# An AdaLN transformer block on one core: a separate home for the second pair's stack, rope tables turned in halves, a later turn of the first maxima, and another order of low parts in units 1, 6 and 7

## The diff under test

The stack of pair 1 gets a buffer of its own at 32 KB, over x tiles that are dead by then; it is loaded in step 12 by SyncE's queue, and its rows of ones are written then. Each rope table is turned and copied in two halves, the second half of the cosines after the first q/k projection and that of the sines after the second. The turn of pair 0's maxima stands at the end of step 14, and VectorE takes it after its rope work; SyncE places it in step 15. In unit 1 the high and low parts of the hidden tile come before those of the weight sums. In units 6 and 7 the sums and low parts of the second sequence's operands are placed anew among VectorE's accumulations.

```diff
--- before.py
+++ after.py
@@ -67,7 +67,7 @@
 MAX_FIRST = {9: 5, 10: 5, 11: 6, 12: 6, 13: 2}
-TURN_FIRST = 14
+TURN_FIRST, EARLY = 14, 12
@@ -208,6 +208,7 @@
         qk = [sb(f"qk{v}", 4 * S, F32R, (112, 64, 80)[v] * KB) for v in range(NV)]
+        qk_early = sb("qk_early", 4 * S, F32R, 32 * KB)
@@ -357,13 +358,17 @@
...
+        def stack(pair):
+
+            return qk_early if pair == 1 else qk[pair % NV]
+
...
                 src = qk_scr[b, gg, :, parts, h:h + 2, :].rearrange("d w u t -> d w (u t)")
-                dst = qk[pair % NV][rows * DH:(rows + 1) * DH, :].bitcast(F32).rearrange("p (w n) -> p w n", w=2)
+                dst = stack(pair)[rows * DH:(rows + 1) * DH, :].bitcast(F32).rearrange("p (w n) -> p w n", w=2)
@@ -449,7 +454,7 @@
...
                 for s in range(2):
-                    sp.dma_start(qk[pair % NV][3 * DH + s:3 * DH + s + 1, 0:2 * S].bitcast(F32),
+                    sp.dma_start(stack(pair)[3 * DH + s:3 * DH + s + 1, 0:2 * S].bitcast(F32),
@@ -472,6 +477,12 @@
...
                     load_x(st + 10)
+                if st == EARLY:
+                    sp.wait_ge(hi_done, NT)
+                    sp.wait_ge(lo_done, low_by_pool(NT - 1))
+                    load_qk(sp, 1)
+                if st == TURN_FIRST + 1:
+                    place_max(0)
@@ -491,8 +502,6 @@
...
                                  ).then_inc(gates_in, 16)
-                if st == TURN_FIRST:
-                    place_max(0)
@@ -600,7 +609,7 @@
...
                 if i in (4, 5):
-                    pe.wait_ge(table_out, 2)
+                    pe.wait_ge(table_out, 2 * (i - 3))
@@ -650,8 +659,8 @@
...
                 q0, c0 = u * S + i * P, (2 + u) * S + k0
-                nc.tensor.matmul(ring_bank(pair, k)[:, 0:width], qk[pair % NV][0:3 * DH, q0:q0 + P],
-                                 qk[pair % NV][0:3 * DH, c0:c0 + width], start=True, stop=True).then_inc(scores, 1)
+                nc.tensor.matmul(ring_bank(pair, k)[:, 0:width], stack(pair)[0:3 * DH, q0:q0 + P],
+                                 stack(pair)[0:3 * DH, c0:c0 + width], start=True, stop=True).then_inc(scores, 1)
@@ -668,8 +677,8 @@
...
                     pe.wait_ge(m_in[pair % NV], 32 * (pair // NV + 1))
-                    pe.wait_ge(k_ones, min(pair, NV - 1) + 1)
-                tile = qk[pair % NV]
+                    pe.wait_ge(k_ones, min(pair, NV) + 1)
+                tile = stack(pair)
@@ -703,11 +712,12 @@
...
             pe.wait_ge(consts, 6)
-            def turn_table(tile, halves):
-                for t in range(NI):
-                    h, t0 = divmod(t, TPC)
+            def turn_table(w, h):
+                tile = (cos_x, sin_x)[w]
+                for t in range(TPC):
+                    x0 = (h * TPC + t) * DH
                     for r in range(4):
-                        inst = nc.tensor.matmul(halves[h][32 * r:32 * (r + 1), t0 * P:(t0 + 1) * P], tile[:, t * DH:(t + 1) * DH],
+                        inst = nc.tensor.matmul(table_halves[w][h][32 * r:32 * (r + 1), t * P:(t + 1) * P], tile[:, x0:x0 + DH],
@@ -720,10 +730,9 @@
...
             pe.wait_ge(mod_done, 1)
-            turn_table(cos_x, table_halves[0])
+            turn_table(0, 0)
             pe.wait_ge(h_done, 1)
-            pe.wait_ge(hv_done, 1)
-            turn_table(sin_x, table_halves[1])
+            turn_table(1, 0)
@@ -739,11 +748,13 @@
...
                     score(*item)
-                if st == TURN_FIRST:
-                    turn_maxima(0)
                 if st == 0:
+                    turn_table(0, 1)
...
                 project_qk(2 * st + 1)
+                if st == 0:
+                    pe.wait_ge(hv_done, 1)
+                    turn_table(1, 1)
@@ -753,10 +764,12 @@
...
                     score(*item)
+                if st == TURN_FIRST:
+                    turn_maxima(0)
...
                 if st in (1, 4):
-                    pe.wait_ge(table_out, 2)
+                    pe.wait_ge(table_out, 4)
@@ -975,11 +988,9 @@
...
-            def take_table(w):
-                act.wait_ge(table_t, w + 1)
-                for h in range(2):
-                    inst = nc.scalar.activation((cos_t, sin_t)[w][:, h * TC:(h + 1) * TC], table_halves[w][h], ACT.Copy)
-                inst.then_inc(table_out, 1)
+            def take_table(w, h):
+                act.wait_ge(table_t, 2 * h + w + 1)
+                nc.scalar.activation((cos_t, sin_t)[w][:, h * TC:(h + 1) * TC], table_halves[w][h], ACT.Copy).then_inc(table_out, 1)
@@ -992,11 +1003,13 @@
...
                 high_h(i)
-            take_table(0)
-            take_table(1)
+            take_table(0, 0)
+            take_table(1, 0)
...
             high_w(2)
+            take_table(0, 1)
+            take_table(1, 1)
@@ -1041,8 +1054,6 @@
...
-            act.wait_ge(qk_mm, NQK)
-            load_qk(act, 1)
@@ -1168,9 +1179,11 @@
...
                     take_first(1, 0)
+                if u:
+                    high_hidden(u - 1, 1)
+                if u == 1:
...
                 if u:
-                    high_hidden(u - 1, 1)
@@ -1390,11 +1403,11 @@
...
                     maxima(*item)
-                if st == TURN_FIRST:
-                    take_maxima(0)
...
                     maxima(*item)
+                if st == TURN_FIRST:
+                    take_maxima(0)
@@ -1530,30 +1543,36 @@
...
                     moments(x_res[:, n * D:(n + 1) * D], n % 2, NT + n + 1)
-                if u == NJ - 2:
-                    sum_x(1, T1)
+                if u == NJ - 1:
...
                     norm2(NI + i)
-                if u:
+                if u == NJ - 1:
                     accumulate(u - 1, 0, 0)
-                    if u == NJ - 1:
-                        low_x(1, B21)
+                    low_x(1, B21)
                     accumulate(u - 1, 0, 1)
-                    if u == NJ - 1:
-                        sum_x(1, T3)
+                    sum_x(1, T3)
                     accumulate(u - 1, 0, 2)
-                    if u == NJ - 1:
-                        sum_x(1, T4)
                     accumulate(u - 1, 0, 3)
-                if u + 1 < NJ:
-                    sum_w(u + 1, 1)
-                if u:
+                    sum_x(1, T4)
+                    accumulate(u - 1, 1, 0)
+                    accumulate(u - 1, 1, 1)
+                    low_x(1, T3)
+                    accumulate(u - 1, 1, 2)
+                    accumulate(u - 1, 1, 3)
+                    low_x(1, T4)
+                elif u:
+                    for t in range(TPC):
+                        accumulate(u - 1, 0, t)
+                    if u + 1 < NJ:
+                        sum_w(u + 1, 1)
...
                         accumulate(u - 1, 1, t)
-                        if u == NJ - 1 and t in (0, 1):
-                            low_x(1, (T3, T4)[t])
+                else:
+                    sum_w(1, 1)
+                if u == NJ - 2:
+                    sum_x(1, T1)
@@ -1593,9 +1612,9 @@
...
-            def ones_rows(v):
-                pool.memset(qk[v][3 * DH:3 * DH + 2, 2 * S:4 * S].bitcast(F32), 1.0).then_inc(k_ones, 1)
-                pool.wait_ge(k_ones, v + 1)
+            def ones_rows(tile, n):
+                pool.memset(tile[3 * DH:3 * DH + 2, 2 * S:4 * S].bitcast(F32), 1.0).then_inc(k_ones, 1)
+                pool.wait_ge(k_ones, n)
@@ -1609,11 +1628,16 @@
...
                     pool.wait_ge(lo_done, low_by_pool(st + 4))
-                    ones_rows(0)
+                    ones_rows(qk[0], 1)
+                if st == EARLY:
+                    pool.wait_ge(hi_done, NT)
+                    pool.wait_ge(lo_done, low_by_pool(NT - 1))
+                    pool.wait_ge(qk_lo_done, 2 * st)
+                    ones_rows(qk_early, 2)
...
             pool.wait_ge(qk_lo_done, NQK)
-            ones_rows(1)
+            ones_rows(qk[1], 3)
@@ -1667,7 +1691,7 @@
...
                     pool.wait_ge(cleared, masked(slot))
-                    ones_rows(2)
+                    ones_rows(qk[2], 4)
@@ -1684,8 +1708,9 @@
...
-            def low_gu(u, m):
-                for k, (first, count, raw) in enumerate(w_pieces(u, m)):
+            def low_gu(u, m, pieces=(0, 1, 2)):
+                for k in pieces:
+                    first, count, raw = w_pieces(u, m)[k]
@@ -1715,7 +1740,11 @@
...
             for u in range(NU):
-                if u:
+                if u == 1:
+                    low_hidden(0, 1)
+                    low_gu(1, 1, (2,))
+                    low_dn(0)
+                elif u:
@@ -1730,7 +1759,7 @@
...
                 if u + 1 < NJ:
-                    low_gu(u + 1, 1)
+                    low_gu(u + 1, 1, (0, 1, 2) if u else (0, 1))
```

## The program it belongs to

```python
mod = (_silu(L0_c) @ L0_wmod).reshape(L0_c.shape[0], 6, 1, -1)
sa, ca, ga, sb, cb, gb = (mod[:, 0], mod[:, 1], mod[:, 2], mod[:, 3], mod[:, 4], mod[:, 5])
ga = (2 * (ga >= 0) - 1) * jnp.maximum(jnp.abs(ga), 0.25)
gb = (2 * (gb >= 0) - 1) * jnp.maximum(jnp.abs(gb), 0.25)
h = _layernorm(x, axis=-1) * (1 + ca) + sa
x = x + ga * _L0_attn_ref(h, ...)      # q, k roped; softmax(q k^T / sqrt(32), causal) v; @ wo.T
h = _layernorm(x, axis=-1) * (1 + cb) + sb
x = x + gb * _L0_ffn_ref(h, ...)       # (silu(h wg^T) * (h wu^T)) wd^T
```

## The kernel as it stood

| what | value |
|---|---|
| median of 3 runs | 1049.95 us (1049.91 to 1052.87) |
| the profiled execution: its time, its span | 1050.01 us, 1048.3 us |
| TensorE matmul busy | 1008.8 us (96%) |
| VectorE, ScalarE, GpSimd busy | 715.4, 441.0, 433.6 us |
| mean granted TensorE clock | 0.987 |
| TensorE waits for xn, line 607 | 9.7 us in 3, longest 7.8 |
| TensorE waits for m_cols, line 661 wide | 4.1 us in 3, longest 3.2 |
| TensorE waits for the load of qk, line 653 | 3.0 us in 1 |
| TensorE waits for hidden, lines 884 and 903 | 3.3 us in 2 and 0.8 us in 1 |
| TensorE waits for x_res, line 884 | 1.3 and 0.8 us |
| TensorE waits with no releaser, line 639 | 1.0 us in 1 |
| VectorE's low parts of the k and v weights (line 1257), start and length | 30.14 us, 4.49 us |
| turning the cosine table, the sine table (64 matmul records each) | 3.64 us, 2.71 us |
| load of pair 1's stack on ScalarE's queue: issue starts, issue takes | 175.37 us, 4.29 us |

### One profiled run, no edit

The page is one execution under the profiler, slowest core; times in us unless marked ns, Lnnn a source line. Parts: engine busy times, 40 slices in busy tenths (PEclk is TensorE's granted clock), DMA queues, the critical chain, the costliest instruction groups (busy, mean ns, idle before and its releaser), DMA issues. The chain is left out here.

```text
span 1048.3 us, 13650 instructions
## 1 busy us (share of the span) xinstructions
PE 1008.8 (96%) x4785; PEld 736.4 (70%) x4785; DVE 715.4 (68%) x1483; ACT 441.0 (42%) x797; POOL 433.6 (41%) x333
## 2 busy tenths in 40 slices
PE   5999998899999999999999899999999999999998
PEld 4688787555555555554678788888787888888887
DVE  5765775567676776771499777879888655566555
ACT  4634422355555555566354454554443222212220
POOL 2335333133332253333247666665685323232341
PEclk8999999799999999999999899999999999999999
DMA  9363645556465465434506353434564443444322
GB/s 362 113 216 101 171 154 157 135 116 135 99 130 112 99 149 123 95 77 123 166 1 221 161 201 131 179 117 177 202 226 165 162 170 141 161 161 159 106 78 80
DMA packets 40483, 152.67 MB, mean 146 GB/s; under 512 B 9040, under 2 KB 9824, under 8 KB 31328
## 3 DMA queue, kind: packets, MB, share of 16 engines
q1 hardware_dynamic: 32432, 94.66, 27.6%
q10 hardware_dynamic: 7984, 57.15, 18.6%
HBM read 96.74 MB, written 50.47 MB: 140 GB/s over the span
## 5 line engine op out<-in xcount | busy, mean ns | idle before, releaser
L1025 ACT ACTIVATE probs<-wide 128x512 f32<-128x512 f32 x288 | 152.8, 601 | 128.1 <-PE wide L676 119.2
L884 PE MATMUL bank<-x_op,w_op 128*128 128x512 f32 x768 | 182.5, 392 | 4.1 <-DVE hidden L1517 3.3
L884 PEld LDWEIGHTS bank<-x_op,w_op 128*128 128x128 f32 x768 | 144.2, 189 | 35.7 <-DVE hidden L1517 3.3
L699 PE MATMUL bank<-probs,v_all 128*33 128x512 f32 (+3 forms) x768 | 139.0, 494 | 0.0
L884 PE MATMUL wide<-x_op,w_op 128*128 128x512 f32 x576 | 137.5, 393 | 1.3 <-DVE x_res L1523 1.3
L1709 POOL TENSOR_TENSOR hid_lo<-hidden,hid_hi 128x1024 fp32r<-128x1024 f32 x32 | 78.5, 2455 | 129.3 <-ACT hid_hi L1124 129.3
L884 PEld LDWEIGHTS wide<-x_op,w_op 128*128 128x128 f32 x576 | 109.3, 190 | 24.7 <-issue 1.7
L1624 POOL TENSOR_SCALAR_AFFINE_SELECT probs<-probs 128x512 f32<-128x512 f32 (+1 forms) x80 | 44.2, 553 | 188.7 <-ACT probs L1025 188.6
L676 PE MATMUL wide<-qk 98*128 98x512 f32 (+3 forms) x384 | 116.9, 366 | 1.5 <-ACT probs L1025 1.1
L1314 DVE CUSTOM_DVE_ANT_0 bank<-bank,mask 128x128 f32<-128x128 f32 (+3 forms) x160 | 78.6, 501 | 45.8 <-PE bank L653 43.9
L653 PE MATMUL bank<-qk 96*128 96x128 f32 (+2 forms) x240 | 89.2, 379 | 4.6 <-DMA qk<-qk_scr 3.0
(11 more groups left out here) (174 smaller groups left out, 1809.4 us busy)
## 6 DMA issues: line engine op xcount, KB each, us to landing
w_scr<-w_op ACTq DMA_DIRECT2D x16, 1792.0 KB, 6.4
w_op<-w_scr SPq DMA_DIRECT2D x16, 1792.0 KB, 7.4
qk<-qk_scr ACTq DMA_DIRECT2D x45, 512.0 KB, 7.8
qk_scr<-roped_hi SPq DMA_DIRECT2D x32, 256.0 KB
qk_scr<-roped_lo SPq DMA_DIRECT2D x32, 256.0 KB
dn_st<-wffn_dram SPq DMA_DIRECT2D x16, 512.0 KB, 3.8
gu_st<-wffn_dram SPq DMA_DIRECT2D x7, 1024.0 KB, 5.4
x_t<-x_dram SPq DMA_DIRECT2D x16, 256.0 KB, 8.9
```

The lines of the kernel that those rows point to most:

```text
L699: inst = nc.tensor.matmul(bank[half][64 * u:64 * u + DH + 1, q:q + width], v_all[:, v0:v0 + DH + 1], probs[slot % NPB][:, u * TC + c:u * T ...
L884: inst = nc.tensor.matmul(ps_bank(product_bank(m, k)), w_cols(m, wp, w, 1)[:, f * P:(f + 1) * P], x_op[x][:, (2 * xp + f) * TC:(2 * xp + f ...
L1025: nc.scalar.activation(probs[slot % NPB][:, u * TC:(u + 1) * TC], exp_bank[n % NW], ACT.Exp).then_inc(exp_done, 1)
```

## On the chip

Run time went down by 1.7%.

| | before | after |
|---|---|---|
| median | 1048.29 us (6 runs, 1045.43 to 1052.87) | 1030.24 us (6 runs, 1028.96 to 1035.29) |
| profiled execution, its span | 1050.01 us, 1048.3 us | 1030.6 us, 1028.9 us |
| TensorE busy | 1008.8 us | 1001.0 us |
| mean granted TensorE clock | 0.987 | 0.997 |

The ratio is 0.9831, with a 95% interval of 0.98 to 0.9863: 1.7% faster, 18.05 us by the medians. The time lies 6.3 us under the forecast and 1.8 us under its range.

A forecast was written before the change was run, and what follows sets the result against it. TensorE's matmuls fill 96% of the span, so the closed gaps and TensorE's granted clock count. The terms sum to 14.5 us, giving 1035.5 us; it said 1036.5, as one wait will probably move, range 1032 to 1042 us.

The forecast's parts named there:

- 1 us held back: Over the whole kernel: 1036.5 us said instead of 1035.5, as one of the closed waits will probably move rather than go.
- Unit 1: Feed-forward unit 1: with GpSimd's low hidden part before the weight sum, the chain comes 2.4 us sooner: minus 2.4 us.
- Units 6 to 8: Wait of 0.82 us in unit 6, 0.76 and 1.34 us at unit 8: go for the most part, minus 2 us.
- The turn of the first maxima: Turn of pair 0's maxima: its 3.20 us cost goes, some returns as a wait for the q/k bank: minus 1.8 us.
- The early stack: Pair 1's first score: 3.04 us wait and halved clock behind it go, 8 us; only 3 if short waits lower the clock.
- The halved tables: Before the first v projection: they fill 1.0 us idle, but VectorE's weight parts bound that stage: minus 0.3 us.
- The strongest way to slower: Step 12's load delays stores in SyncE's queue; projections stall 14 us, clock falls 6.6 us more: 1056 us; slower: 0.01.

## Review

### Why the prediction was wrong in its size

The forecast was 1036.5 us, from a sum of 14.5 us off the 1049.95 us of three runs, with 1 us held back. The measured time is 1030.24 us. **The main cause of the gain is that idle gaps of TensorE were closed, and with two of them, the wait of 3.04 us for pair 1's stack and that of 2.89 us in unit 1, the stretches at half clock behind them.** Of the 19.4 us between the two traces 9.3 were won between the third q/k projection and the turn of pair 1's maxima, 6.1 between the first output projection and the first down products, where unit 1 lies, and 3.8 in the seven units up to the down products of unit 7. TensorE's idle time fell by 11.6 us, and its busy time, for the same matmuls, by 7.8 us. The direction and the places were right. The sum was too small for these reasons.

- **Unit 1, forecast 2.4 us, is the step that failed most.** The forecast had GpSimd's low part of the hidden tile moved up, so that VectorE and TensorE behind it come 2.4 us sooner. The wait was counted, the clock behind it was put at nothing, though the row of that wait showed six matmuls in 2.92 us, where six take 1.52 us at full clock (at 792.04 us of the same trace). The granted clock was 0.50 from 590 to 594 us, and the 18 matmuls behind the wait took 7.09 us instead of 4.08. With the new order in unit 1 alone the kernel took 1042.84 us against 1047.58, 4.7 us less; the whole change without it took 1036.22 us, 6.0 us more than with it (6.7 us, when each is set against the kernel before that ran beside it). The profile of before had the costliest fall of five, 3.0 us for these 18 matmuls; the other four with the wait lost 1.6 to 1.75 us.
- **Units 6 to 8, forecast 2 us, were worth 4.** The three waits there print 0.82, 0.76 and 1.34 us, 2.92 in all, and the forecast took one third off ("for the most part") for no reason in the rows. They went altogether, and they had cost more than printed: with VectorE's new order there alone the time from the first down products to those of unit 7 was 213.69 instead of 217.69 us, and the kernel took 1041.56 instead of 1046.54 us. The clock was 1.00 all along, so it is not the clock. Of the last 1.1 us, 0.5 are hidden by the records, which end 0.16 us behind the point at which the next matmul could start; 0.3 are slower first products behind the stops; and 0.2 lie in one block without a stop, for a reason that stays open.
- **The turn of the first maxima, 1.8 us, was right for the waits.** 3.20 us became 0.45 and 0.91 us. **The early stack, 8 us for wait and clock, was right in the sum of both:** 9.8 us were forecast for the two, 9.3 measured in the traces between the third q/k projection and the turn of pair 1's maxima, and the first value products start at 193.14 us, where 193 was forecast. The split was not: the turn alone gave 5.9 us (1040.61 against 1046.54), the stack alone 7.4 us (1040.14 against 1047.58), 13.3 in all against the 9.3, so by the medians they overlap. In the one trace with the turn alone the wait for the stack is 1.02 us and the clock does not fall behind it. That the sum came out is in part luck: two other executions with the wait of 3.2 us lost clock behind it as well, which the forecast did not count.
- **The halved tables, forecast 0.3 us, gave nothing.** With whole tables the kernel took 1031.08 us, inside the spread of the kernel after. In the profiled execution the third projection even started 1.23 us later than before: the first one started early, stopped three times for ScalarE's and VectorE's parts (1.31, 0.47 and 1.19 us), and the clock was 0.66 and 0.50 from 28 to 32 us. Another execution with halved tables had two stops and no slow matmuls behind them, and lost nothing. The forecast saw that these parts bound the stage, but not that an early start breaks one wait into several, with a fall of the clock as a risk.
- **The starting level was high.** 1049.95 us was the median of three runs; over 44 runs of the kernel before the median is 1047.5 us, from 1041.8 to 1055.2. Six runs beside the kernel after gave 1048.29 us, so 1.7 of the 6.3 us that were missed are this level, and the profile that the forecast was read from, at 1050.01 us, lay above the typical one. For 38 of these runs the mean granted clock is known, and the time goes with it: the fastest, 1041.82 us, had 0.996, and the three slowest, 1053.9 to 1055.2 us, 0.985 to 0.987. The six of the kernel after had 0.995 to 1.000.
- **The 1 us held back for a wait that moves was not needed.** The waits that took the place of the closed ones were small, 0.45 and 0.91 us at the turn, and one in unit 1 grew from 0.41 to 0.66 us.

The strongest way to slower, that the load in step 12 would hold up the stores and the projections, did not show. The load is issued at 142.96 us in the kernel after, and TensorE has no wait there longer than 0.67 us, which the kernel before had as well.

What each part alone gained by the medians adds up to 23.0 us (4.7, 7.4, 5.9 and 5.0), and the whole to 18.05 us; the excess agrees with the overlap of turn and stack, which alone won 7.8 and 5.9 us in their traces, between the third projection and the turn of pair 1's maxima, and together 9.3. The medians by themselves do not show it, as the interval of each part reaches some 3 us to either side.

Granted clock in the eight traces (each a profile of one execution) behind three places; "fell" means a window under 0.95, waits are in us, and "none" is none over 0.7 us:

| kernel | behind the turn of the maxima | at pair 1's start | in unit 1 |
|---|---|---|---|
| before | wait 3.20, stayed | wait 3.04, fell | wait 2.89, fell |
| unit 1's order alone | wait 3.22, fell | wait 2.42, fell | none, stayed |
| early stack alone | wait 3.22, fell | none, stayed | wait 2.88, fell |
| units 6 and 7 alone | wait 3.21, stayed | wait 2.24, fell | wait 2.90, fell |
| later turn alone | 0.45 and 0.91, stayed | wait 1.02, stayed | wait 2.94, fell |
| all but unit 1 | 0.45 and 0.91, stayed | none, stayed | wait 2.89, fell |
| after with whole tables | 0.45 and 0.91, stayed | none, fell | none, stayed |
| after | 0.45 and 0.91, stayed | none, stayed | none, stayed |

The column of unit 1 settles its cause: five of five executions with the wait fell, three of three without it did not. The first column says that elsewhere the same wait can cost a fall or none from one execution to the next, and the second that a fall can come without the wait (once in four); what decides it there stays open.

### What to carry to other kernels

Price an idle gap of TensorE with the durations behind it, not by the idle time alone: if the next matmuls of the same shape take twice as long, the row already holds the second half of the cost. Read the granted clock in short windows behind every gap that is as long as those that brought a fall here (2.2 us and more, and once three stops of 1.3 us and less in a row), before summing. And take the level from as many runs as there are: where a clock fall comes and goes, the kernel's own spread (13 us here) comes near what is to be forecast (18 us).

### What the runs showed of the hardware that was not expected

- The wait of 3.2 us at the turn of the maxima was followed by a lower clock in two of four executions (0.60 and 0.72, or 0.75 and 0.91, in the two windows of 5 us from 165 to 175 us) and left it at 1.00 in the other two. The Trainium skill has the number of slow matmuls differ from run to run for the same kernel (TensorE: Matmul & The Clock Gate, What's actually happening). The traces agree as far as they go, each being one execution of another kernel: the same 18 matmuls behind the same wait of 2.9 us took 7.09, 5.83, 5.80, 5.65 and 5.81 us, against 4.08 us at full clock.
- The clock can fall with no wait over 0.33 us in the 15 us before: in the kernel after with whole tables it was 0.88 and 0.50 from 185 to 195 us, at pair 1's first scores, where the three other kernels with the early stack kept 1.00, and so did the one with the later turn alone, behind a wait of 1.02 us.
- The length of one gap does not settle it either: the waits of 3.20 and 3.21 us in two executions left the clock at 1.00, and stops of 1.31, 0.47 and 1.19 us between short runs of matmuls were followed by 0.66 and 0.50 in the kernel after (28 to 32 us).
